# An attention and feed-forward layer on 8 cores: attention rebuilt on row tiles, o' added to x, and the last pass kept on chip

## The diff under test

- Seven half slabs (112 units) run ahead of attention, 74 units beside it. V is computed before QK.
- An attention step is 16 tokens of a half tile: four 32-row tiles for the scores, into all four banks of `pS`, two exponentials of 1024 columns, four 32-column tiles for the reductions, whose ones columns sit in `vm` itself. After each step's scores and reduction come 18 or 19 GEMM matmuls.
- The identity is added to every weight slab (`eye`), so x @ (W + I) holds the residual; `xr` and `res` are gone.
- o' (o less the mean) is added to `xT` tile by tile (`fold`), and later units read the sum; weights of half slabs 0 to 10 are still summed. Units on raw x are still corrected. The variance comes from squares of the sum on DVE and a matmul with ones.
- Half slabs 13 to 15 are kept for a last stage (512 and 256 columns per matmul), with the corrections in between. A tile of z (13 half slabs) is loaded once into what was `xT`; the normalised tile is written to y from there. `u` is gone.
- In the last stage DVE scales and adds bias, POOL adds the piece of z, DVE takes statistics (`corr_a`, `corr_b`).
- The router is a GEMM job; top 8 is taken by `max` and `match_replace`.

```diff
+AHEAD = 7
+SUMMED = 11
+NSTEP = 8 * T
...
-    for h in range(2, 14):
+    for h in range(2, AHEAD):
         order += [(h, t) for t in range(T)]
+def gemm_mms(n):
+    return 18 + n % 2
+W_BEFORE = {4: 10, 5: 24, 6: 38, 7: 52}
...
+                def scores(n):
+                    a, hf, s = n // 8, (n // 4) % 2, n % 4
+                    if n >= 1:
+                        te.wait_ge(s_ex.h, 2 * n)
+                    for g in range(4):
+                        r = slice(32 * g, 32 * g + 32)
+                        ins = te.matmul(pC[g], KM[a % 2][hf][r, :],
+                                        QE[hf][r, s * 512:s * 512 + 512], start=True, stop=True)
+                def reduce_p(n):
+                    H, s = n // 4, n % 4
+                    te.wait_ge(s_ex.h, 2 * n + 2)
...
+                            te.wait_ge(s_xt.h, H)
+                    for g in range(4):
+                        b = (s * 4 + g) * 32
+                        ins = te.matmul(pN[32 * g:32 * g + 32, :], m[f"vm{H % 2}"][:, b:b + 32],
+                                        PB[n % 2][:, g * 512:g * 512 + 512],
+                                        start=(s == 0), stop=(s == 3))
+                for n in range(NSTEP):
+                    a, i = n // 8, n % 8
+                    scores(n)
+                    if n >= 1:
+                        reduce_p(n - 1)
+                    for x in range(gemm_mms(n)):
+                        mm(k, c)
...
+                        if x == 9:
+                            if i == 1 and a >= 1:
+                                turn_e(2 * a - 1)
+                            if i == 2 and a >= 1:
+                                mean_o(a - 1)
+                            if i == 5:
+                                turn_e(2 * a)
+                            if i == 7 and a >= 1:
+                                var_x(a - 1, 2 * a + 1)
...
+                for t in range(2, T):
+                    unit_u(t)
+                    unit_v(t)
...
+                def expand(a, hf):
+                    s_qx.inc(v.tensor_tensor(
+                        QE[hf].rearrange("p (j d) -> p j d", j=16),
+                        QM[hf].unsqueeze(1).to_broadcast([128, 16, 128]),
+                        m["dmask"].rearrange("p (j d) -> p j d", j=16), ALU.mult))
+                def fold(a):
+                    s_fold.inc(v.tensor_tensor(xT[:, a, :, :], xT[:, a, :, :],
+                                               oT(a).unsqueeze(1).to_broadcast([128, NCH, 128]),
+                                               ALU.add))
+                def squares(a):
+                    for half in range(2):
+                        src = xT[:, a, 16 * half:16 * half + 16, :]
+                        put(v.tensor_tensor(sq, src, src, ALU.mult))
+                        own()
+                        put(v.tensor_tensor(m["sq"][:, 0:1024], m["sq"][:, 0:1024],
+                                            m["sq"][:, 1024:2048], ALU.add))
+                        own()
+                        ins = v.tensor_tensor(m[f"sr{half}"], m["sq"][:, 0:512],
+                                              m["sq"][:, 512:1024], ALU.add)
...
+                for a in range(T):
+                    if a >= 1:
+                        extract(2 * a - 1)
+                    expand(a, 1)
+                    if a >= 1:
+                        div(2 * a - 1)
+                    if a + 1 < T:
+                        prep(a + 1)
+                    if a >= 1:
+                        finish_o(a - 1)
+                        fold(a - 1)
+                    extract(2 * a)
+                    if a + 1 < T:
+                        expand(a + 1, 0)
+                    div(2 * a)
+                    if a >= 1:
+                        squares(a - 1)
...
+                    if a >= 1:
+                        variance(a - 1)
...
+                def corr_a(i):
...
+                    s_ct.inc(v.scalar_tensor_tensor(m[f"tm{i % 2}"], m["bb8"][:, j * 512:j * 512 + 512],
+                                                    m["std"][:, t:t + 1], pC[i % 4],
+                                                    ALU.mult, ALU.add))
+                def corr_b(i):
...
+                    put(v.bn_stats(bn2[:, t, 6 * j:6 * j + 6], rows[t][:, j * 512:j * 512 + 512]))
...
+                    piece = rows[t][:, j * 512:j * 512 + 512]
+                    s_ca.inc(g.tensor_tensor(piece, m[f"tm{i % 2}"], piece, ALU.add))
+                def load_row(t):
+                    s_row[t][0].inc(sy.dma_start(rows[t][:, 0:1536], z_d[r, 0:1536]), 16)
+                    s_row[t][1].inc(sy.dma_start(rows[t][:, 1536:ZCOLS], z_d[r, 1536:ZCOLS]), 16)
```

More of the change, by code:

```diff
@@ L58, in landed, with ahead_order @@
         eng.wait_ge(self.s[i % self.r].h, 16 * (i // self.r + 1))
-def gemm_order():
-    order = []
-    for t in range(12):
+def ahead_order():
+    order = [(0, 0), (0, 1), (1, 0), (1, 1)]
+    for t in range(2, 12):
         order += [(0, t), (1, t)]
@@ L82, with beside_order @@
[L82 to L92, removed]
-for _t in range(T):
[L94 to L97, removed]
+    return order
+def gemm_mms(n):
+    return 18 + n % 2
+def beside_order():
+    per = sum(gemm_mms(n) for n in range(NSTEP)) / NSTEP
+    total = sum(gemm_mms(n) for n in range(NSTEP)) // NCH
+    left = {h: list(range(T)) for h in range(AHEAD, 12)}
+    order = []
+    h = AHEAD
+    for j in range(total):
+        s0, s1 = j * NCH / per, (j + 1) * NCH / per
+        raw = [t for t in left[h] if s1 <= 8 * (t + 1) + 1 and h < SUMMED]
+        has = [t for t in left[h] if s0 >= 8 * (t + 1) + 6]
+        t = max(raw) if raw else min(has)
+        left[h].remove(t)
+        order.append((h, t, not raw))
+        if not left[h]:
+            h += 1
+    assert h == 11, h
+    return order, left[11]
@@ new lines @@
+JOBS += AFTER
+NJOB = len(JOBS)
+RAW = {(h, t): not o for kind, h, t, o in JOBS if kind == "z"}
+FIRST, FINAL = {}, {}
+RAWEND = {}
+STORE = {}
+BY_ACT, BY_DVE, BY_AR = {}, {}, {}
+for _k, (_kind, _h, _t, _o) in enumerate(JOBS):
+    if _h is not None:
+        FIRST.setdefault(_h, _k)
+        FINAL[_h] = _k
+        STORE[_k] = len(STORE)
+    if _kind == "z":
+        BY_ACT[_k] = len(BY_ACT)
+        if not _o:
+            RAWEND[_t] = _k
+    elif _kind == "d":
+        BY_DVE[_k] = len(BY_DVE)
+    else:
+        BY_AR[_k] = len(BY_AR)
@@ new lines, in build_program @@
+        assert c2 <= regV + 2 * NT, (c2, regV)
+        place(regC, ("w2", NCH * HW, BF16))
+        f1 = regC + NCH * HW * 2
+        place(f1, ("tm0", 512, F32), ("tm1", 512, F32), *[(f"yo{i}", 512, F32) for i in range(3)])
+        w2at = regC
+        w12n = (w2at - (wat + NCH * HW * 2)) // 2 + NCH * HW
+        w12h = nc.alloc_sbuf_tensor_at("w12", [128, w12n], BF16, offset=wat + NCH * HW * 2)
+        m = {k: v.ap() for k, v in mem.items()}
+        rows = [nc.alloc_sbuf_tensor_at(f"row{t}", [128, D], BF16,
+                                        offset=base0 + row_home(t) * D * 2).ap() for t in range(T)]
@@ new lines, in _ @@
+                for k in range(NA):
+                    for c in range(NCH):
+                        mm(k, c)
+                te.wait_ge(s_kv.h, 64)
+                for gq in range(4):
+                    bank = pN if gq % 2 == 0 else pM
+                    if gq >= 2:
+                        te.wait_ge(s_ve.h, gq - 1)
+                    for c in range(NCH):
+                        ins = te.matmul(bank.rearrange("p (t n) -> p t n", t=4), wv[:, c, :],
+                                        xT[:, 4 * gq:4 * gq + 4, c, :],
+                                        start=(c == 0), stop=(c == NCH - 1))
+                    s_vq.inc(ins)
@@ new lines, in _ @@
+                assert k == NB and c == 0
+                reduce_p(NSTEP - 1)
+                for k in range(NB, NJOB):
+                    kind, h, t, o = JOBS[k]
+                    for c in range(NCH):
+                        mm(k, c)
+                        if k == NB and c == 16:
+                            turn_e(2 * T - 1)
+                        if k == NB + 1 and c == 16:
+                            mean_o(T - 1)
+                        if k == NB + 5 and c == 24:
+                            te.wait_ge(s_ot.h, T)
+                            var_x(T - 1, 2 * T)
+                        if k == FIRST[12] - 1 and c == 16:
+                            turn_h(0)
+                        if kind == "d" and t + 1 < T and c == 16:
+                            turn_h(t + 1)
@@ new lines, in unit_u @@
+                def unit_u(t):
+                    out = pF[t % 2]
+                    if t < 2:
+                        evicted(te, NJOB - 2 + t)
+                        assert (NJOB - 2 + t) % 2 == t % 2
+                    else:
+                        te.wait_ge(s_ue.h, t - 1)
+                    for c in range(NCH):
+                        if t == 0:
+                            if c % 8 == 0:
```

(160 more changed lines are left out.)

1245 lines of the change are left out of this document (531 added, 714 removed).

## What the kernel has to compute

```python
q = einsum('bsD,Ddh->bsdh', x, Wq) + bq              # 128 x 32 per token
k, v = x @ Wk + bk, x @ Wv + bv                      # 128 per token
p = softmax(q[d,h] * k[e] / sqrt(128) over e)        # summed over h in the einsum below
o = einsum('bsde,bse->bsd', p, v)                    # scores come from einsum('bsdh,bse->bsde')
x = layernorm(x + broadcast(o over the 32 heads))
base = x @ base_W.T + base_b
w = top 8 of softmax(x @ router_W.T + router_b), mapped to 8 experts
x = layernorm(x + base + ((x @ A) * w) @ B * 2)
```

## Where the time went without the edit

| what | before |
|---|---|
| median time (3 runs) | 2241.9 us (2222.35 to 2242.0) |
| profiled execution: span of its slowest core | 2239.2 us (cores 2192.3 to 2239.2) |
| mean granted TensorE clock, that core | 0.837 |
| busy: PE / DVE / ACT / POOL | 1443.3 / 1128.8 / 531.9 / 256.6 us |
| HBM read / written | 256.59 / 77.60 MB |
| chain that ended last | DMA 35%, PE 29%, DVE 17%, issue 9% |

### Its profile

One profiled execution on the slowest core, in us unless ns is written; L12 is line 12 of the kernel. 1 busy time (PEld: TensorE's weight loads), 2 busy tenths in 40 slices (PEclk: granted clock), 3 DMA queues, 4 the chain that ended last, 5 costly groups with the idle time before them and its releaser, 6 DMA issues.

```text
span 2239.2 us, 33132 instructions; the slowest of 8 cores (2192.3 to 2239.2 us)
## 1 busy us (share of the span) xinstructions
PE 1443.3 (64%) x11248; PEld 1019.5 (46%) x11248; DVE 1128.8 (50%) x1656; ACT 531.9 (24%) x920; POOL 256.6 (11%) x407
## 2 busy tenths in 40 slices
PE   1769999907888876877777754976556354433540
PEld 0558888805644443444434434864443142322330
DVE  1301677662166666675666735648686652332210
ACT  0001111000055554545544530100000012122333
POOL 2001111110100101101010000002223211110000
PEclk9989999958998988989888877987887577766775
DMA  9997999991012524324242245214634444444444
GB/s 88 160 167 115 170 152 154 162 162 30 14 35 82 118 85 108 94 64 119 83 102 85 71 105 105 47 37 103 141 102 119 117 121 141 126 133 141 147 150 158
DMA packets 182133, 247.12 MB, mean 110 GB/s; under 512 B 25040, under 2 KB 130000, under 8 KB 179664
## 3 DMA queue, kind: packets, MB, share of 16 engines
q0 software_dynamic: 25728, 89.26, 25.3%
q1 hardware_dynamic: 156240, 155.75, 24.9%
HBM read 256.59 MB, written 77.60 MB: 149 GB/s over the span
## 4 chain that ended last, share of the span: by engine, by line
DMA 35%; PE 29%; DVE 17%; issue 9%; ACT 3%; SPq 3%; POOL 2%; DVEq 1%; another core or an unknown queue 1%; ACTq 0%; POOLq 0%
PE pF L537 17%; DMA up<-u 9%; DMA wqs<-wq 7%; DMA rp<-res 6%; DVE wr L822 5%; DMA xr<-xr 5%; DMA z<-zo 4%; PE pN L628 4%; PE pS L610 3%; DMA w<-wt 3%; SPq L54 3%; PE pS L584 3%; DVE wqk L841 3%; ACT y L808 2%; DVE ub L1068 2%
## 5 line engine op out<-in xcount | busy, mean ns | idle before, releaser
L537 PE MATMUL pF<-w,xT 128*128 128x256 bf16 x8192 | 1087.6, 295 | 415.1 <-DVE tmpd L1039 288.2
L537 PEld LDWEIGHTS pF<-w,xT 128*128 128x128 bf16 x8192 | 837.0, 105 | 654.9 <-issue 505.3
L736 ACT ACTIVATE p<-pS 128x1024 bf16<-128x1024 f32 x256 | 261.3, 1022 | 305.5 <-PE pN L632 294.4
L822 DVE TENSOR_REDUCE wr<-w 128x64 bf16<-128x2048 bf16 x64 | 229.4, 3607 | 52.6 <-DMA w<-wt 52.6
L841 DVE TENSOR_REDUCE wqk<-wqs 128x64 bf16<-128x2048 bf16 x64 | 145.1, 2280 | 216.8 <-DMA wqs<-wq 216.8
L628 PE MATMUL pN<-p,vm 128*32 128x512 bf16 x512 | 111.1, 427 | 159.8 <-DVE tmpx L887 157.0
L721 ACT ACTIVATE zo<-pF 128x256 bf16<-128x256 f32 x192 | 73.2, 381 | 421.6 <-PE pF L537 275.0
L347 POOL TENSOR_TENSOR t<-zp,rp 128x512 f32<-128x512 bf16 x96 | 111.2, 1158 | 515.1 <-DVE ub L1068 260.8
L930 DVE TENSOR_TENSOR rs<-xr,ob 128x512 bf16<-128x512 f32 x128 | 89.0, 696 | 114.2 <-DMA xr<-xr 110.4
L1052 DVE TENSOR_TENSOR ul<-tmpd,rd 128x256 bf16<-128x256 f32 x32 | 13.6, 425 | 250.9 <-ACT y L808 246.8
L808 ACT ACTIVATE y<-up,nm,rs 128x512 f32<-128x512 bf16 x112 | 89.6, 811 | 188.5 <-DMA up<-u 187.7
(11 more groups left out here) (104 smaller groups left out, 983.6 us busy)
## 6 DMA issues: line engine op xcount, KB each, us to landing
w<-wt POOLq DMA_DIRECT2D x64, 512.0 KB, 13.9
wqs<-wq POOLq DMA_DIRECT2D x64, 512.0 KB, 10.6
xr<-xr SPq DMA_DIRECT2D x128, 256.0 KB, 3.7
y<-y SPq DMA_DIRECT2D x128, 256.0 KB, 2.3
xT<-xt POOLq DMA_DIRECT2D x16, 1024.0 KB, 104.7
res<-rs SPq DMA_DIRECT2D x128, 128.0 KB, 2.7
up<-u SPq DMA_DIRECT2D x112, 128.0 KB, 3.3
z<-zo SPq DMA_DIRECT2D x192, 64.0 KB, 3.4
```

The lines of the kernel that those rows point to most:

```text
L537: ins = te.matmul(pF[k % 2][:, 0:HW], xT[:, t, c, :], W[h % 2][:, c, :], start=(c == 0), stop=(close and c == NCH - 1))
L736: s_ex.inc(sc.activation(PB[G % 2], pS[G % 2], AF.Exp, scale=SCALE_Q))
L822: s_wr.inc(v.reduce_sum(WRt[:, h * HW + 64 * j:h * HW + 64 * j + 64], src, axis=AX.X))
```

## Forecast, written ahead of the run

Each stage was bound differently: transfers up to about 600 us, DVE in attention, PE's matmuls in the last tiles. 595 + 465 + 125 + 260 = 1445 us; with handshakes 1465 us, range 1395 to 1565.

## Timing with the edit

The edit saved 37.4% of the run time.

| | before | after |
|---|---|---|
| median time | 2239.23 us (4 runs, 2222.35 to 2242.0) | 1398.63 us (4 runs, 1396.01 to 1420.18) |
| ratio | | 0.6256, 95% interval 0.622 to 0.6293 |
| profiled execution: span of its slowest core | 2239.2 us | 1398.2 us (cores 1363.9 to 1398.2; the run's time 1399.77) |
| mean granted TensorE clock, that core | 0.837 | 0.964 |
| busy: PE / DVE / ACT / POOL | 1443.3 / 1128.8 / 531.9 / 256.6 us | 1212.8 / 809.0 / 445.4 / 219.3 us |

One of the four executions after (1420.18 us) and some of the experiments' ran with the cores of one die at a lower clock than those of the other; the ratio, the profiles and the experiments' times leave such executions out.

The account below looks back on a forecast made before the run.

Parts of the forecast that it names:

- Four row-tiled score matmuls run together: In attention: four score matmuls on row tiles should run together, as column-tiled reductions starting within 0.01 us of each other do.
- a step needs about 2.9 us: In attention: a step's GEMM of 2.0 us hides under the exponentials, and a step needs about 2.9 us.
- The 23 us a tile: In attention: the time of a tile made of steps of about 2.9 us, before DVE's larger need.
- 26 to 28 us a tile, 30 where a slab is summed: DVE in attention: expansions 4.6, fold 4.5, squares 8.4, small work 9 us; more where a slab is summed.
- attention takes about 465 us: Attention as a whole, with DVE needing the most time a tile: about 465 us instead of 670.
- The stage ahead of attention ends near 595 us: Before attention: transfers set the pace, bytes stay, 16 more GEMM units run in their shadow, V precedes Wq's summing.
- Behind attention 125 and 260 us remain of 940: Behind attention: round-trip waits go; 22 units and 16 routers take about 125 us, then tiles, corrections and tail about 260.
- Handshakes add 20 us to the sum of 1445: Whole kernel: handshakes between engines in order add some to the stages' sum of 1445 us, so 1465 us.
- The slower ending that was named: Neither tiling together, exponentials hiding nothing (740 us), last part keeping 940 us: about 2280 us; chance of slower 0.01.
- The old kernel's 940 and 670 us: The prediction's times for the old kernel: some 940 us behind attention and 670 us in attention.

## Afterwards

### Why the kernel became 840 us faster, and where the prediction was right and wrong

**The main cause.** PE no longer stands still for other engines. It stood for 796 us of 2239 before, and for 185 of 1398 after: 611 of the 841 us. The other 230 are PE's busy time (1443 and 1213 us), and most of them are the clock, which fell with the stops: busy time times granted clock, added up over the stages, is 1227 us at full clock before and 1172 after, so by this estimate 55 us are work that went and 175 are clock. Two places gave the time: the part behind attention (930 to 369 us) and attention (697 to 409 us); the part ahead of attention gave nothing (612 to 620 us).

**Behind attention, 561 us.** The largest item shown is the way of intermediate rows through HBM: taking the reloads out of the old kernel saved 237 us there (177 for u, the sums that await the second layer norm, and 60 for z and res, the stored GEMM results and the rows with o added). A round trip of every finished row tile, put into the new kernel, cost 243 us in its last stage with no engine work added; it was a harsher one than the old kernel's, so it shows the kind of loss and not its size. DVE's work is next: with the column sums of four half slabs run over one chunk of 32 the part lost 63 us more, and with DVE's second pass over each piece cut, 60 more. The new kernel has no column sums there at all, and its second pass is on POOL. Each saving is what it gave behind those named before it; together they bring the old kernel's 930 to 570. The other 201 us were not isolated; the new kernel also takes 512 columns a matmul there, drops the stores of u, and normalises tile by tile beside the GEMM instead of mostly behind it.

**Attention, 288 us.** In the old kernel, without the reloads of xr (x in float32, for the residual) it took 646 to 648 us (49 less); with DVE's extraction of the finished sums one group earlier and the column sums beside it cut, 506 (140 less). Both are stops: of 157 us that PE waited for the extraction, 10 are left there, and 14 in the new kernel. The new kernel asks less of DVE beside attention (289 us instead of 451): the 128 passes for the residual, 89 us, are gone, column sums take 29 us instead of 72, and the order is new; which of these did most was not tried. The 97 us from 506 to 409 are no stops (PE stands 22 us in the one and 31 in the other) but PE's own time. Six GEMM units fewer beside attention are 192 matmuls of 0.109 us, 21 us; the rest, about 76, fits the number of visits, the turns of PE to scores and reductions, halved from 256 to 128: by the timeline 128 x 0.66 = 84 us. This split is an estimate; that visits have such a price is shown, since cutting every step of the new kernel in two, 128 visits more, cost 105 us. Row tiles pay here through fewer visits: four tiles run together in the time of one (0.40 us), and a visit costs the same with two tiles as with four.

Point by point:

- *Four row-tiled score matmuls run together, and a step needs about 2.9 us:* right. They run in 0.40 us, a step of 19 matmuls takes 2.84 us. The 23 us a tile that were made of it left out the small matmuls and the waits between steps; a tile took 25.6.
- *DVE needs more than that, 26 to 28 us a tile, 30 where a slab is summed, so attention takes about 465 us:* this step failed, in size and in what bounds. DVE's passes were priced from a 512-element pass of 0.70 us and a column sum of 2048 in 2.28 us; the new ones, dense bf16 operands in SBUF, take 1.22 us for 2048 and 2.29 us for 4096, about half (and 0.43 us for 512). The two expansions, the fold and the squares come to 9.4 us a tile, not 17.5. DVE was busy 289 us of attention, 18 us a tile, and PE (378 of 409 us) set the pace. The Trainium skill has this in VectorE: DVE Perf Modes, the perf-mode tier table: a tensor_tensor of 2048 bf16 elements in SBUF runs at twice the rate, in 1224 ns, a reduction at the single rate; the section on auto-detection asks for a step of one on every operand, which the old mask, repeated along the innermost axis, lacks. The trace agrees: 1216 and 1225 ns, beside 2280 ns for the reduction and 700 ns for the 512 masked elements. A row of one kind of instruction cannot price another kind.
- And had DVE needed that much, 465 us would probably have been too little: with 138 us of DVE work added by repeating its wide passes (18 to 27 us a tile) attention took 524 us, 32.8 a tile. Busy time alone is not the period where PE waits in order for a DVE result once a tile, and its clock drops to 0.86 for it.
- *The stage ahead of attention ends near 595 us:* 25 us too low. The 16 units more and V did hide; but the queue of casting loads stood. The load of half slab 2 waits for the last unit of half slab 0, and now Wk, Wv and Wq stand behind it, where before it stood itself behind Wk, Wv and the first pieces of Wq: the DMA share in 112 to 224 us was 0.72 where it had been 0.90, and the first Wq sum began at 247 us instead of 189. This is read from the traces; no run isolates it.
- *Behind attention 125 and 260 us remain of 940, since the waits on round trips of u, res and z go:* right in size (125.5 and 243.5). As a cause it was less than half of the story: the reloads gave 237 of 561 us when taken out alone. And z does not go: it is still stored and loaded, in two transfers a tile, and POOL waited 36 us for it.
- *Handshakes add 20 us to the sum of 1445:* no such addition was left; the time, 1398.6 us, ended near the low end of the range (1395 to 1565), 66 us under the forecast of 1465. The first stage took 25 us more than forecast, attention 56 less, the last stage 16 less, and the 20 did not come. Errors of opposite sign met: with the first stage at 595 the time would have been about 1374, below the range, so that the range held was in part luck.
- The slower ending that was named, matmuls one after another, exponentials not hidden and 940 us kept, asked for all three at once; none came. (The old kernel's 940 and 670 us, from which the prediction counted, are 930 and 697 by the bounds used here.)

### What to carry to other kernels

Price a DVE pass from a row of the same operation, types and operand steps; bf16 element-wise passes with a dense innermost axis ran at nearly twice the rate of the reductions of Wq (1.22 and 2.28 us for 2048 elements), and a 512-element pass took 0.43 us dense and 0.70 us with an operand repeated along the innermost axis. Where engines work in order for each other, look for the result that PE waits for and ask what stands ahead of it in the other engine's queue: moving it and trimming what stood there gave 140 us of 646 with no matmul changed. Judge a stage by the order in which results are handed over and not by busy time alone: 27 us of DVE work a tile, part of it right ahead of such a result, made a period of 32.8 us. Keep a finished tile on chip until it is final, and make visits between kinds of matmul fewer rather than shorter.

### What the runs showed of the hardware

- A stop costs twice. After a stop of 4.84 us, ten matmuls took 2.34 us instead of 1.27, which is the lower of the two clock levels (1.2 and 2.4 GHz). In attention of the old kernel the granted clock was 0.88; with most stops gone and the same matmuls it was 0.98. With a round trip of the row tiles put into the new kernel, the last stage fell from 0.96 to 0.75.
- A visit costs PE 0.33 us for scores and 0.33 us for reductions with four tiles in each, and 0.31 and 0.33 us with two; with the waits, 128 visits more cost 0.82 us each.
- One 1 MB store and 8 pieces of 128 KB read back for each of 15 tiles cost 243 us in the last stage, 16 us a tile, though the median landings were only 7.3 and 3.5 us: the delay of each tile was passed on through the reuse of its place.
